# Token routing through a sorted list, with weighted expert rows accumulated onto the output

### Which function is being tuned?

```python
# N = 6250 nodes, D = 512, E = 100000 edges, 8 experts, FF = 256, top 2
xn = layernorm(x)
x = x + gnn(xn, W, b, edges) + linear_attention(xn, qkv_w, proj_w, proj_b)   # "mixing" ends here
xt = layernorm(x)
logits = xt @ Wg                                   # [N, 8]
top_logits, top_idx = top_k(logits, 2)
top_w = softmax(top_logits)
combine = sum(one_hot(top_idx, 8) * top_w[..., None], axis=-2)
out = 0
for e in range(8):
    out = out + combine[:, e:e+1] * (silu(xt @ W1[e]) @ W2[e])
return x + out
```

### What does the change do?

Four things change. (1) In `mix` the new x goes straight to the output. The expert weights are loaded there, split into high and low parts by ScalarE and GpSimd (32 units of 128x512, one after each of the first 28 tiles, four at the end) and stored. (2) `route` scatters nothing. It stores normalised rows in token order, with the two weights in two more columns. After the picks it builds, from 114 columns of places in 6 batches, one-hot matrices on VectorE that PE multiplies into lists: which token stands at each sorted slot. (3) `experts` gathers the rows of each tile by indirect DMA, scales the results by the weight, and adds them onto the output by an indirect DMA that accumulates. The two adds of a pair are issued one behind the other; those of the pair before must have landed before the next pair's gathers and adds are issued and before ScalarE starts on its SiLU. (4) The combining stage, the splits in `experts` and the zero rows are gone.

The diff, cut to its core:

```diff
...
+                def high_unit(e, b):
+                    n = 2 * e + b // 2
+                    act.wait_ge(w_raw_loaded[b % 2], 16 * n + 16)
+                    act.wait_ge(w_two_stored[b % 2], 16 * n + 16)
+                    act.copy(w_two[b % 2][:, 0, :], w_raw[b % 2]).then_inc(w_first, 1)
+                staggered(act, (1, high_parts), (2, scale_sum), first=high_unit, turns_of_first=NEXP - 1)
+                for b in range(4):
...
-                staggered(pool, (3, times_k), (2, add_bias), (0, add_up))
+                def low_unit(e, b):
+                    pool.wait_ge(w_first, 4 * e + b + 1)
+                    pool.tensor_tensor(w_two[b % 2][:, 1, :], w_raw[b % 2], w_two[b % 2][:, 0, :].bitcast(F32),
+                                       ALU.subtract).then_inc(w_second, 1)
+                staggered(pool, (3, times_k), (2, add_bias), (0, add_up), first=low_unit, turns_of_first=NEXP - 1)
+                for b in range(4):
+                    low_unit(NEXP - 1, b)
...
+                def store_unit(e, b):
+                    sp.wait_ge(w_second, 4 * e + b + 1)
+                    to = (w1_parts, w2_parts)[b % 2]
+                    sp.dma_start(to[bass.ds(e, 1), :, :, b // 2, :].rearrange("e p a f -> p (e a) f"), w_two[b % 2][:, :, :].bitcast(F32)
+                                 ).then_inc(w_two_stored[b % 2], 16)
+                def store_and_load(e, b):
+                    store_unit(e, b)
+                    if b < 2:
+                        load_unit(e, b + 2)
+                    elif not isinstance(e, int) or e < NEXP - 1:
+                        load_unit(e + 1, b - 2)
+                sp.wait_ge(weight_lo_set, C + 1)
+                for b in (0, 1):
+                    load_unit(0, b)
+                staggered(sp, (4, load_q), (3, load_x), (0, store), first=store_and_load, turns_of_first=NEXP - 1)
                 sp.wait_ge(x2_stored, 16 * NT)
+                for b in range(4):
+                    store_and_load(NEXP - 1, b)
...
+                for k in range(CHUNKS):
+                    sp.wait_ge(weighed, k + 1)
+                    sp.dma_start(token_rows[k * CHUNK * P:(k + 1) * CHUNK * P, :].rearrange("(t p) d -> p t d", p=P),
+                                 rows[k % 3][:, :, :]).then_inc(rows_stored[k % 3], 16)
+                for n in range(3):
+                    sp.wait_ge(rows_stored[n], 16 * len(range(n, CHUNKS, 3)))
...
-                for t in range(NT):
-                    if t % CHUNK == 0:
-                        pool.wait_ge(place_set, t // CHUNK + 1)
-                        pool.wait_ge(acc_set, t + CHUNK + CHUNK)
-                    for n in (0, 1):
-                        pool.indirect_dma_start(sorted_rows, bass.IndirectOffsetOnAxis(place[:, t, n:n + 1], 0),
-                                                acc[:, t, :], None).then_inc(scattered, 16)
-                pool.wait_ge(scattered, 16 * 2 * NT)
...
+                for k in range(BATCHES):
+                    pe.wait_ge(hot_built, 2 * k + 2)
+                    pe.wait_ge(hot_coded, k + 1)
+                    for s in range(BATCH_COLS):
+                        last = pe.matmul(ps_list[:, 0:2 * TILES], in_hot[k % 2][:, :, s],
+                                         coded[k % 2][:, :, :, s].rearrange("p a t -> p (a t)"),
+                                         start=k == 0 and s == 0, stop=k == BATCHES - 1 and s == BATCH_COLS - 1)
+                    last.then_inc(hot_used, 1)
...
+                for k in range(BATCHES):
+                    act.wait_ge(hot_built, 2 * k + 1)
+                    act.activation(coded[k % 2][:, 0, :, :].rearrange("p t s -> p (t s)"),
+                                   tile_hot[k % 2][:, :, :].rearrange("p t s -> p (t s)"), ACT.Copy,
+                                   scale=row_one[:, 0:1]).then_inc(hot_coded, 1)
...
+                dve.wait_ge(root_set, 3)
+                for k in range(BATCHES):
+                    def of(table, n):
+                        return table[:, k * BATCH_COLS:(k + 1) * BATCH_COLS].rearrange(
+                            "p (a s) -> p a s", a=1).broadcast_to([P, n, BATCH_COLS])
+                    if k >= 2:
+                        dve.wait_ge(hot_used, k - 1)
+                    dve.tensor_tensor(tile_hot[k % 2], number[:, 0:TILES, :], of(tile_h, TILES), ALU.is_equal
+                                      ).then_inc(hot_built, 1)
+                    dve.tensor_tensor(in_hot[k % 2], number, of(in_tile_h, P), ALU.is_equal)
+                    dve.wait_ge(hot_built, 2 * k + 1)
+                    dve.tensor_tensor(coded[k % 2][:, 1, :, :], tile_hot[k % 2], of(code_h, TILES), ALU.mult
+                                      ).then_inc(hot_built, 1)
+                step(dve.tensor_copy(bounds[:, 0:NEXP], starts[0:1, :]))
+                step(dve.tensor_copy(bounds[:, NEXP:NEXP + 1], ends[0:1, NEXP - 1:NEXP]))
+                dve.wait_ge(hot_used, BATCHES)
...
+                def take(n):
+                    pool.indirect_dma_start(rows[n][:, :], None, token_rows,
+                                            bass.IndirectOffsetOnAxis(take_now[:, n:n + 1], 0)
+                                            ).then_inc(rows_loaded[n], 16)
+                def add(n):
+                    pool.indirect_dma_start(out, bass.IndirectOffsetOnAxis(add_now[:, n:n + 1], 0), y[n][:, :], None,
+                                            compute_op=ALU.add).then_inc(added[n], 16)
...
+                def pair(g):
+                    pool.wait_ge(index_set, 2 * g + 3)
+                    for n in (0, 1):
+                        pool.wait_ge(x_turned, 2 * g + n + 3)
+                        pool.wait_ge(weighed, 2 * g + n + 3)
+                        settle(pool)
+                        take(n)
+                    pool.wait_ge(index_set, 2 * g + 4)
+                    for n in (0, 1):
+                        pool.wait_ge(y_set[n], g + 2)
+                        settle(pool)
+                        add(n)
+                count = pairs_of(pool)
+                pair(0)
+                with pool.Fori(1, count) as g:
+                    for n in (0, 1):
+                        pool.wait_ge(added[n], 16 * g)
                     settle(pool)
-                    for plain, parts in zip(raw, (w1_t, w2_t)):
-                        pool.tensor_copy(parts[b][0][:, :, :], plain[b][:, :, :]).then_inc(weights_split, 1)
-                    pool.wait_ge(weights_split, 4 * e + 2)
...
                     act.wait_ge(y_ready, 2 * g + 1)
-                    act.wait_ge(y_stored, 16 * g + 16)
+                    act.wait_ge(weighed, 2 * g + 1)
+                    settle(act)
+                    act.activation(y[0][:, :], ps_y[0][:, :], ACT.Copy, scale=weight[:, bass.ds(2 * g, 1)]
+                                   ).then_inc(y_set[0], 1)
+                pair(0)
+                with act.Fori(1, pairs_of(act)) as g:
+                    act.wait_ge(added[0], 16 * g)
+                    settle(act)
+                    pair(g)
...
+                def weigh(g, n):
+                    dve.tensor_scalar(weight[:, bass.ds(2 * g + n, 1)], is_second[:, bass.ds(2 * g + n, 1)],
+                                      rows[n][:, D + 1:D + 2], rows[n][:, D:D + 1], ALU.mult, ALU.add
+                                      ).then_inc(weighed, 1)
...
+                def start_pair(g):
+                    for n in (0, 1):
+                        dve.wait_ge(rows_loaded[n], 16 * g + 16)
+                        settle(dve)
+                        weigh(g, n)
+                    next_take(g + 1)
+                    for n in (0, 1):
+                        low_x(g, n)
...
+                    start_pair(g + 1)
+                def last_y(g):
+                    dve.wait_ge(y_ready, 2 * g + 2)
+                    settle(dve)
+                    dve.tensor_scalar(y[1][:, :], ps_y[1][:, :], weight[:, bass.ds(2 * g + 1, 1)], None, ALU.mult
+                                      ).then_inc(y_set[1], 1)
...
+                with dve.Fori(1, pairs_of(dve)) as g:
+                    pair(g)
-                combine(NT - 1, 0)
+                        dve.wait_ge(added[n], 16 * g)
+                    settle(dve)
+                    next_add(g)
+                    last_y(g)
...
-                def combine(t, b):
-                    dve.wait_ge(chosen_loaded[b], (t - b) * 8 + 32)
-                    for k, done in ((0, part_set), (1, combined)):
-                        if k == 1:
-                            dve.wait_ge(part_set, t + 1)
-                        dve.scalar_tensor_tensor(x2[:, t, :], chosen[b][:, k, :], top_w[:, k, bass.ds(t, 1)], x2[:, t, :],
-                                                 ALU.mult, ALU.add).then_inc(done, 1)
```

More of the change, by code:

```diff
@@ L61 @@
 NWB = 3 * D // P
-PAIRS = 2 * NT * P // (2 * P) + NEXP
+PAIRS = -(-2 * N // (2 * P)) + NEXP
+TILES = 2 * PAIRS
+SLOTS = TILES + 4
+ROW = D + 2
+SECOND = 64
+BIG = 16384.0
```

(135 more changed lines are left out.)

417 lines of the change are left out of this document (187 added, 230 removed).

### Where does the old version spend its time?

One profiled execution on the slowest core, in us unless ns is written; L12 is line 12 of the kernel. 1 busy time (PEld: TensorE's weight loads), 2 busy tenths in 40 slices (PEclk: granted clock), 3 DMA queues, 4 the chain that ended last, 5 costly groups with the idle time before them and its releaser, 6 DMA issues. The chain is left out here.

```text
span 2384.4 us, 41438 instructions
## 1 busy us (share of the span) xinstructions
PE 1860.2 (78%) x9997; PEld 1316.8 (55%) x9998; DVE 1328.6 (56%) x2746; ACT 598.6 (25%) x1090; POOL 1261.2 (53%) x1269
## 2 busy tenths in 40 slices
PE   2770888899999999999997999998941999999200
PEld 1660455555555555555554777776631888878200
DVE  3788344444444444555555999998541444444454
ACT  0754111111111111111111222221631666656100
POOL 0221777777777777777773455554575111120476
PEclk9999999999999999999998999999975999999655
DMA  4306777777777777777774233332365566655687
GB/s 158 123 0 227 229 226 217 222 228 228 229 217 227 223 226 220 225 224 220 228 216 148 93 113 112 106 117 102 121 261 219 192 204 203 198 180 187 199 271 232
DMA packets 181009, 451.10 MB, mean 189 GB/s; under 512 B 24845, under 2 KB 25870, under 8 KB 180986
## 3 DMA queue, kind: packets, MB, share of 16 engines
q0 software_dynamic: 80128, 263.26, 37.2%
q1 hardware_dynamic: 80418, 149.13, 18.8%
q10 hardware_dynamic: 20440, 38.45, 4.4%
HBM read 339.11 MB, written 111.63 MB: 189 GB/s over the span
## 5 line engine op out<-in xcount | busy, mean ns | idle before, releaser
L1452 POOL DMA_INDIRECT gathered<-gather_table,src_now x784 | 749.6, 956 | 272.2 <-issue 224.2
L1486 PE MATMUL ps_sum<-gathered,one_hot 128*128 128x512 f16 x1952 | 458.1, 382 | 71.0 <-DMA gathered<-gather_table,src_now 48.9
L1565 DVE TENSOR_SCALAR one_hot<-iota,tile_start,dst_col 128x128 bf16 x976 | 247.2, 337 | 242.7 <-issue 242.6
L1486 PEld LDWEIGHTS ps_sum<-gathered,one_hot 128*128 x1952 | 175.8, 98 | 313.2 <-issue 130.3
L1553 DVE TENSOR_TENSOR acc<-acc,ps_sum x245 | 168.3, 687 | 279.8 <-PE ps_sum L1486 277.3
L138 PE MATMUL ps_qv<-w_qkv_thi,xn_tlo 128*128 128x512 f32 x392 | 165.0, 421 | 0.0
L138 PE MATMUL ps_qv<-w_qkv_thi,xn_thi 128*128 128x512 f32 x392 | 154.6, 394 | 0.0
L138 PE MATMUL ps_qv<-w_qkv_tlo,xn_thi 128*128 128x512 f32 x392 | 154.1, 393 | 0.0
L241 POOL TENSOR_TENSOR acc<-proj_t,g 128x512 f32 (+1 forms) x49 | 63.4, 1294 | 169.7 <-DVE g L359 169.7
L963 DVE TENSOR_TENSOR s_tlo<-s,s_thi 128x256 fp32r<-128x256 f32 x106 | 69.8, 663 | 132.5 <-ACT s_thi L927 132.5
L864 POOL DMA_INDIRECT chosen<-expert_rows,place_now x98 | 104.8, 1069 | 37.2 <-issue 21.6
(11 more groups left out here) (308 smaller groups left out, 4261.3 us busy)
## 6 DMA issues: line engine op xcount, KB each, us to landing
rows<-sorted_rows SPq DMA_DIRECT2D x55, 512.0 KB, 3.7
expert_rows<-y SPq DMA_DIRECT2D x53, 512.0 KB, 3.0
gathered<-gather_table,src_now POOLq DMA_INDIRECT x784, 3.8
q_rows<-q ACTq DMA_DIRECT2D x49, 256.0 KB, 3.8
proj_rows<-q_rows SPq DMA_DIRECT2D x49, 256.0 KB, 2.8
x_rows<-acc SPq DMA_DIRECT2D x49, 256.0 KB, 2.0
x_e<-x_rows SPq DMA_DIRECT2D x49, 256.0 KB, 3.2
x_rows_b<-in_x SPq DMA_DIRECT2D x48, 256.0 KB
```

The costliest lines, as they stand in the source:

```text
L1452: pool.indirect_dma_start(ring[:, g, e, :, :].rearrange("p a d -> p (a d)"), None, table, bass.IndirectOffsetOnAxis(src_now[b][:, g * GE + ...
L1486: last = pe.matmul(ps_sum[:, half, :], one_hot[:, half, e, :], ring[:, g, e, part, :], start=e == 0 and part == 0, stop=e == GE - 1 and pa ...
L1565: last = dve.tensor_scalar(one_hot[:, half, e, :], iota[:, :], start, dst_col[:, bass.ds(at * GE + e, 1)], ALU.add, ALU.is_equal)
```

### What were the times without the change?

| stretch (us from the start) | what runs | what the rows of that stretch show |
|---|---|---|
| 1475 to 1625 | mixing, steady | DVE busy 24.52 of each 25 us, PE 22.8 to 23.4, POOL 12.8 to 13.8 |
| 1700 to 1750 | choosing experts | PE 23.10 of 25, DVE 16.4, ACT 16.9 |
| 1775 to 1800 | scatters only | POOL 19.16 of 25, PE, DVE, ACT 0 |
| 1845.98 to 2222 | 53 pairs | PE chain of 2.87 (`ps_h`), 0.87 (`ps_x_e`), 2.82 (`ps_y`) for a pair; with five gaps around `DVE s_tlo` |
| 2223.41 to 2376 | combining | PE and ACT 0, POOL about 18.5 of 25, DMA 0.87 |

### What did the forecast say?

It took VectorE to bound mixing and a serial accumulate chain of 11.1 us a pair the experts: 2382 + 20 (mixing) + 8 (tail) - 5 (routing) + 42 (experts), about 2447; predicted 2445 us, range 2370 to 2510.

### Faster or slower?

The kernel now needs 4.5% more time.

The changed kernel takes 2490.48 us, the median of 4 runs (2489.5 to 2492.6), against 2381.28 us for the kernel before in the same series: 1.0449 times as long, with a 95% interval of 1.0433 to 1.0466. The forecast was 2445 us, with a range of 2370 to 2510.

The account below looks back on a forecast made before the run.

Parts of the forecast that it names:

- 6.5 us to the issue of an add: Expert loop: from the previous landed add, through ScalarE, VectorE, PE and GpSimd work, about 6.5 us to the first add's issue.
- 4.6 us for its landing: Expert loop: an add lands in 4.6 us, as an indirect transfer did in an earlier profile.
- The terms that the prediction lists: Expert loop: table load 1.28, SiLUs and casts 0.4 each, low part 0.4, matmuls 1, scaling 0.6; GpSimd operations 1.27 each.
- The table load of 1.28 us on ScalarE: Expert loop: after the landed add, each pair starts with a table load on ScalarE, 1.28 us.
- 590 us were forecast: Expert loop: 53 pairs of about 11.1 us take 590 us, 42 us more than 390 plus 158 before.
- some 65 were forecast: Whole kernel: loss over the kernel before, from 20 for mixing, 8 for tail, minus 5 for routing, 42 for experts.
- The prediction's strongest case for a faster kernel: Expert loop and routing: add lands in about 3 us, list 20 us shorter, about 2335 us; chance of faster 0.18.
- 20 us for VectorE being slowed by a fourth GpSimd operation for each tile: Mixing: in each of the first 28 tiles a fourth GpSimd operation slows VectorE by about 0.7 us.
- 8 us for the tail: End of mixing: the last four weight units, with their loads and stores, add about 8 us.
- the reading of long VectorE operations as a price of every GpSimd operation: Mixing: VectorE already shares something with GpSimd, as 16-column operations last 958 ns, 392-column ones beside GpSimd DMA issues 0.57 us.
- An estimate of 45 us for 18 VectorE operations of some 2.4 us each: Routing: about 18 batch operations of 2166 or 2432 columns replace the scatters, 45 us; list ready near 1825.
- 5 were forecast: Routing: scatters go and the list comes, so the experts start perhaps 5 us earlier.

### Why was the prediction right, and which of its terms missed?

**The main cause.** The changed kernel is slower (2490 against 2381 us) because each pair of tiles waits for the accumulate of the pair before to land ahead of its SiLUs and its gathers. A pair takes 11.1 to 11.2 us where PE's own work for one had taken 6.6 before. With nothing changed but the place of the two waits, ScalarE's behind its SiLUs and GpSimd's behind its gathers, the kernel took 2348.9 us, 142 us less in span, and was 1.6% faster than the kernel before. The matmuls, the bytes and the serial adds were the same, and the DMA engines were busier in the faster kernel (0.68 of the loop against 0.56), so their bandwidth was not the cause. PE's clock did not set the pace either, as PE was busy for only 442 of the 635 us of the changed loop; but the granted clock rose from 0.82 to 0.91 as the gaps shrank, and what part of the 142 us this gave was not separated.

**Expert loop: the mechanism and the time of a pair were right.** The prediction built 11.1 us from 6.5 us to the issue of an add and 4.6 us for its landing. Measured were 6.2 and 5.04, in sum 11.24 in one pair and 11.14 on average outside collisions with weight loads. That the 11.1 us came so near is in part luck. The terms that the prediction lists add up to 4.9 us for ScalarE, VectorE and PE and to 3.8 us for GpSimd, and 6.5 is neither; and errors cancelled inside. The table load of 1.28 us on ScalarE, one in each of 53 pairs before, happens once in the changed kernel's loop; why was not tried. Against that stand terms that were not counted: 0.9 us for the two weights and the copy of the indices, and 0.87 us until GpSimd starts on its gather. The landing itself was 0.4 us longer than the 4.6.

**Expert loop: its total was too small.** 590 us were forecast and 635 measured. So the kernel lost 109 us where some 65 were forecast, and its 2490 us lie in the upper part of the range. The missing 45 are the loads of the next experts' weights, which fall together with six landings of between 8.7 and 10.6 us in place of 5.0 (27.7 us; a run without these loads was not made), and the filling and emptying of the loop (13.6 us to the first add, and 14.3 from the last pair's first add to the end in place of one more interval of 11.1). Removing the stage that combined the results did save its 160 us or so, and the loop spent them and 84 more.

**What accumulating costs.** With a scatter that overwrites in its place, which leaves out the sums, and every wait kept, the kernel took 2398.2 us: landing 3.0 in place of 5.0, a pair 9.22 us. The Trainium skill, "DMA: Bandwidth & Descriptors", in its rules for kernel authors, says that an accumulating DMA reads its destination and writes it later with nothing holding the bytes in between, so that beside another access of the same bytes one has to wait for the earlier DMA's semaphore. By that rule the wait has to stay wherever two pairs can hold rows of one token; no run here shows what becomes of the sums without it, and the kernel of 2348.9 us keeps it and only has it in another place. What overlapping adds would give was not tried. The prediction's strongest case for a faster kernel took about 3 us for the landing, from a plain scatter of the kernel before; that is what a plain scatter needs here too, but not an accumulating one.

**Mixing: sum nearly right, cause wrong.** The prediction counted 20 us for VectorE being slowed by a fourth GpSimd operation for each tile, and 8 us for the tail. Measured were 23.7 us together, near the sum by luck, as next to nothing of it is the slowing: the 512-column operation took 1415 ns where it had taken 1404, the 16-column one 966 where 958, and the 49 tiles together 358.1 us where 357.6. The 23.7 us are 18.6 us in place of 2.1 between VectorE's last statistics and routing, 6.7 us of late first loads, and those 0.5. With the last four weight units in the loop the 18.6 us became 6.7 and the kernel took 2478.8 us; so the four units cost 12 us where 8 were forecast. The 6.7 us left are the last tile's store to the output, for which SyncE waited 6.2 us, where the store of the kernel before landed in 2.0: a term that the prediction did not have. The step that failed is the reading of long VectorE operations as a price of every GpSimd operation. GpSimd had idled before its last addition of each tile, 170 us in all and 121 after the change; the added work went into such gaps and did not lengthen the VectorE operations beside it.

**Routing: the start of the experts was nearly right, the limit was not.** An estimate of 45 us for 18 VectorE operations of some 2.4 us each stood for the list of tokens. It was said to follow from an operation of 392 columns in 0.57 us, but in proportion that row gives about 3.1 us for 2166 columns. The operations took 1.34 to 1.49 us, 25 us in all. The Trainium skill, "VectorE: DVE Perf Modes", section "Mode 2×_1P — pack two bf16 into one 32-bit read", gives two results per cycle for packed 16-bit operands. The trace agrees that they go faster: 2166 f16 elements took 1.35 us, 1.6 a nanosecond, where 392 f32 elements took 0.57 us, 0.7 a nanosecond, though part of that difference can be the shortness of the second. The list took 50.9 us all the same (1793.95 to 1844.84), because PE's 114 matmuls of 228 columns need 46.7 us at a granted clock of 0.50. Routing became 3.8 us shorter, and 5 were forecast. Had VectorE been the limit, the list would have taken some 25 us in place of 50.9 (an estimate from VectorE's busy time).

### What carries over to other kernels?

A DMA that must land before the next of its kind may start costs its latency once in each turn of the loop, and more where the wait stands ahead of work that does not need it: here the same wait placed ahead of ScalarE's SiLUs and GpSimd's gathers, and not behind them, cost 142 us over 53 pairs. Moved as far as it goes it still left about 9 us for a pair, in part because tiles with one buffer have to wait for the landing too. When a change removes a stage that was bound by transfers and puts a transfer into a loop that was bound by PE, price one turn of the new loop as a chain, from issue to issue, and compare it with PE's time for a turn before counting the removed stage as gained. An operation added to a second engine that has gaps need not slow the first, even where single operations of the first look stretched; and a few units of side work left behind a loop can cost more than many inside it: here four behind it cost 12 us, and 28 inside it less than 1.

### What did the runs show of the hardware?

- An accumulating indirect DMA of 128 rows of 2 KB held GpSimd 1.6 us at its issue and landed in 5.0 us (median of 106); the same without accumulating took 1.0 and 3.0 us.
- The six landings that fell together with two 1 MB loads took 8.7 to 10.6 us.
- PE ran the whole list of 114 matmuls, 46.7 us without a gap, at a granted clock of 0.50. It had been idle for 15 us ahead of it; in the stage before, from 1710 to 1780 us, the clock had been 1.00. Why it did not come back during the list was not tried.
- GpSimd's subtractions for the weights (1.3 us each, 28 in the loop of mixing) left the mean times of the two VectorE operations of 512 and 16 columns within 1% of before, 1415 and 966 ns.
- The plain store of the last tile of x to the output, 106 rows, kept SyncE waiting 5.3 us, and 6.2 us in another run; the store of 128 rows to a scratch tensor in the kernel before landed in 2.0 us.
